# Moving both layer norms' sums and the read of the projection's banks to ScalarE, and the modulation to the first four units

## The chip, the cores and the metric

The kernel runs on one core of a Trainium2 chip. The metric is the device time of one execution in microseconds (us); the time given for a kernel is the median of several runs. A profiled execution shows every engine: TensorE (PE; its weight loads are PEld), VectorE (DVE), ScalarE (ACT), GpSimd (POOL) and SyncE (SP), which issues most DMAs.

## The reference

One transformer block with adaptive layer norm, B = 4 sequences of T = 1024 rows of D = 256 values:

```python
mod = (silu(c) @ wmod).reshape(4, 6, 1, 256)
sa, ca, ga, sb, cb, gb = mod[:, 0] ... mod[:, 5]        # shift, scale, gate for each half
ga, gb = sign(.) * maximum(abs(.), 0.25)
h = layernorm(x) * (1 + ca) + sa
x = x + ga * attention(h)     # a causal sum over time of values times phasors, 16 heads of 64, then @ Wo
h = layernorm(x) * (1 + cb) + sb
x = x + gb * moe(h)           # router, top 2 of 16 experts with a capacity, gate/up/silu/down
```

The attention has two kinds of heads sums: v times a fixed rotor table ("position") and v times the phasors of the keys ("assoc"); both are cumulative sums over t, turned back and divided by sqrt(t).

## The kernel before, in words

All engines run hand-written instruction lists with semaphores between them; an engine takes its list strictly in order. The attention half is a loop over 64 **units** (`NU`), u = 8g + cb: g is one of 8 **windows** of 512 rows (two per sequence: the first has w = 0, the second w = 1), cb one of 8 blocks of 128 channels. Each engine has its own copy of this loop, written in source order:

- PE, unit v: `turns_of_keys(v + 1)` into the single bank U (waits `r_done`, so for VectorE's `turns(v)`), `values(v)`, what `tp_uses(v)` puts into the shared bank TP, and `project_out(v - 4)`, which gathers a window's 8 blocks in banks WO and WO+1. PE's unit u + 1 therefore runs beside VectorE's unit u.
- VectorE, unit u: `turns(u + 1)`, `position_products`, `assoc_products`, `position_sums` (scans), `assoc_sums`, `assoc_probe`.
- ScalarE, unit u: `trigs(u + 1)`, the emptying of TP (`empty_bank`), `round_turns(u + 2)`, `copy_odd_values(u + 1)`, and where w = 0 `carry_sums(u)`.
- GpSimd, unit u: `pos_probe(u)` (1024 elements), `odd_products(u + 1)` (512), the adding DMA of `add_heads_of_kinds`, and `add_parts(u - 1)`, which makes the operand of `project_out`.

Once per window come the two layer norms and the end of the projection. In unit 4, VectorE's `read_heads(g - 1)` gates and scales the two WO banks in place (4 instructions) and adds them to the rows of x in `xr` (4 more); it then makes the second norm's statistics of `xr`. In unit 0 it makes the first norm's statistics of the next window in `xa`. GpSimd's `rstd` turns a variance into a factor and a shift; ScalarE's `ln_apply` applies them; PE transposes the result in units 4 and 5 (first norm, "ln1") and 7 and 0 (second norm, "ln2"). PE's first `project_out` of a window may only start when `x2_done` says that the banks were read.

The modulation vectors come from 8 products of 1.7 us on PE (`modulation_rows`) and one of small matmuls: four in units 0 to 2, the other five in units 6 to 9 and 11, through the bank TP, where each stands between a transposition of Wv (`transpose_wv`) and the next step. `even_fix` (32 matmuls) is in unit 10. VectorE's `finish_modulation` works on the vectors in units 3 to 6 (GA), 10 (CB1) and 11 to 14 (GB).

SyncE's queue per window: the next rows of x into `xa` (waits for the transpositions), then the store of x2, the load of `xr`, the zeroing of a part of y_scratch, the store of h2, and in window 1 all 16 DMAs of eight experts' gate and up weights; behind them in the queue comes the load of window 3's rows into `xa`, whose statistics VectorE makes in unit 16.

The second half (routing, 79 blocks of expert work, combining) follows the loop and begins at about 556 us.

## Time and profile before

| | us |
|---|---|
| median of 3 runs | 923.75 (921.38 to 928.25) |
| the profiled execution's own time | 919.88 |
| its span from first to last instruction | 918.0 |
| VectorE busy in the span | 640.1 (70%) |
| PE, GpSimd, ScalarE busy | 711.9, 598.2, 410.2 |
| granted TensorE clock, mean | 0.894 |

How to read it: 1.9 us of the profiled execution lie outside the span. Its time is 3.9 us under the median. The busy share is an average over stages of different kind, so what follows cuts the span into stages. In a timeline row the first number is the start, the second how long the row took; x4 merges four instructions one behind the other.

### The profile page before, as it was taken

Reading aid. Unit: us, or ns where it says so; the run is one execution under the profiler, and the core shown is the slowest. Engines: PE = TensorE matmul, PEld = TensorE weight load, DVE = VectorE, ACT = ScalarE, POOL = GpSimd, SP = SyncE. Lnnn points to the kernel's source line nnn. Section 1 sums busy time; section 2 is a strip of 40 time slices with the busy share of each in tenths; the row PEclk is TensorE's granted clock in tenths of the full one; section 3 lists DMA queues with packets and bytes.
Section 4 is the critical chain, followed back from the end, with each engine's and each line's share of the span. In section 5 each row is a group of like instructions: output and inputs, shape, how many; then the busy total and the mean of one; then the engine's idle time right before and its main releaser. Section 6 shows DMA issues by size and latency. Waiting matters only on the chain.

```text
span 918.0 us, 11766 instructions
## 1 busy us (share of the span) xinstructions
PE 711.9 (78%) x2530; PEld 432.9 (47%) x2531; DVE 640.1 (70%) x1220; ACT 410.2 (45%) x1024; POOL 598.2 (65%) x668
## 2 busy tenths in 40 slices
PE   3786688758988889888899763138999999999900
PEld 2343355435655456554565552124665665555500
DVE  3698669969999999999999967992222222222258
ACT  3773443536845568445674411242333333333342
POOL 6675456847887878878778641245777777778610
PEclk9888999979999999999999885558999999999965
DMA  5543223854643746437464348802222222222287
GB/s 143 193 78 69 46 46 69 234 155 93 183 92 91 184 93 183 90 77 192 102 161 91 77 131 286 286 18 89 89 80 86 86 82 86 77 86 85 72 298 267
DMA packets 67613, 113.54 MB, mean 124 GB/s; under 512 B 8880, under 2 KB 46768, under 8 KB 67568
## 3 DMA queue, kind: packets, MB, share of 16 engines
q0 software_dynamic: 16656, 53.75, 26.1%
q1 hardware_dynamic: 48800, 59.27, 18.9%
q8 instruction: 16, 0.26, 0.1%
q10 hardware_dynamic: 2112, 0.01, 0.1%
q14 instruction: 29, 0.24, 0.1%
HBM read 48.66 MB, written 31.33 MB: 87 GB/s over the span
## 4 chain that ended last, share of the span: by engine, by line
PE 38%; DVE 19%; POOL 15%; issue 11%; DMA 10%; ACT 3%; SPq 2%; DVEq 1%; POOLq 0%; ACTq 0%
PE ps L708 16%; PE ps L724 7%; DMA position_heads<-egu 6%; POOL position_heads L1444 5%; PE ps L520 4%; POOL egu L1436 3%; PE ps L596 3%; POOL head_parts L1458 3%; PE ps L605 3%; DVE egu L1099 2%; PE ps L700 2%; PE ps L716 2%; DVE ps L1108 2%; DVE trig L1321 2%; SPq L419 2%
## 5 line engine op out<-in xcount | busy, mean ns | idle before, releaser
L596 PE MATMUL ps<-egu,attention_weights 128*128 128x512 f32 x256 | 133.5, 647 | 44.7 <-DVE turns L1059 43.4
L1444 POOL TENSOR_TENSOR position_heads<-egu,rotor_tables 128x1024 f32<-128x1024 f32 x64 | 139.6, 2181 | 43.8 <-DVE egu L1099 38.9
L520 PE MATMUL ps<-attention_weights,head_parts 128*128 128x256 f32 x512 | 134.7, 411 | 31.0 <-DVE xr_and_h L1052 25.2
L708 PE MATMUL ps<-egu,xgT 128*128 x316 | 152.5, 605 | 2.5 <-issue 1.1
L1368 DVE TENSOR_TENSOR head_parts<-head_parts,ps 128x256 f32<-128x256 f32 x79 | 33.3, 421 | 145.4 <-ACT head_parts L954 145.4
L605 PE MATMUL ps<-egu,attention_weights 128*128 128x512 f32 x256 | 128.8, 628 | 0.0
L520 PEld LDWEIGHTS ps<-attention_weights,head_parts 128*128 128x128 f32 x512 | 102.2, 208 | 51.1 <-DVE xr_and_h L1052 27.4
L1436 POOL TENSOR_TENSOR egu<-egu,rotor_tables 128x512 f32<-128x512 f32 x64 | 78.4, 1225 | 57.4 <-ACT egu L806 45.7
L1458 POOL TENSOR_TENSOR head_parts<-position_heads 128x512 f32<-128x512 f32 x63 | 96.6, 1534 | 16.5 <-DMA position_heads<-egu 16.5
L1552 POOL DMA_INDIRECT y_scratch<-xr_and_h,row_indices x79 | 78.7, 996 | 26.0 <-issue 20.8
L954 ACT ACTIVATE head_parts<-ps 128x256 f32<-128x256 f32 x79 | 30.3, 383 | 142.9 <-PE ps L708 142.9
L1548 POOL DMA_INDIRECT xa<-h_scratch,row_indices x79 | 79.5, 1007 | 20.6 <-issue 14.7
L596 PEld LDWEIGHTS ps<-egu,attention_weights 128*128 128x128 f32 x256 | 49.9, 201 | 90.3 <-DVE turns L1059 44.8
L605 PEld LDWEIGHTS ps<-egu,attention_weights 128*128 128x128 f32 x256 | 53.3, 208 | 69.6 <-issue 66.7
L724 PE MATMUL ps<-rotor_tables,h2T 128*128 x316 | 81.5, 380 | 0.7 <-ACT h2T L958 0.7
L1120 DVE TENSOR_TENSOR egu<-ps,trig 128x1024 f32<-128x1024 f32 x64 | 77.8, 1215 | 1.2 <-DMA position_heads<-egu 0.5
L708 PEld LDWEIGHTS ps<-egu,xgT 128*128 128x128 f32 x316 | 54.4, 192 | 45.2 <-issue 45.0
L850 ACT ACTIVATE rounded_turns<-ps 128x512 f32<-128x512 f32 x64 | 37.7, 590 | 78.0 <-PE ps L596 78.0
L862 ACT ACTIVATE abs_turns<-turns 128x512 f32<-128x512 f32 x64 | 39.8, 622 | 64.4 <-DVE turns L1059 64.2
L1452 POOL DMA_DIRECT2D position_heads<-egu x63 | 55.7, 884 | 9.3 <-issue 5.1
L806 ACT ACTIVATE egu<-ps,gate_cols 128x256 f32<-128x256 f32 x64 | 30.3, 473 | 69.9 <-PE ps L605 69.9
L1364 DVE COPY xgT<-ps 128x256 f32<-128x256 f32 x79 | 33.5, 424 | 38.4 <-PE ps L700 38.4
(197 smaller groups left out, 1308.1 us busy)
## 6 DMA issues: line engine op xcount, KB each, us to landing
position_heads<-egu POOLq DMA_DIRECT2D x63, 512.0 KB, 4.6
y_scratch<-xgT SPq DMA_DIRECT2D x8, 1024.0 KB, 6.6
egu<-y_scratch SPq DMA_DIRECT2D x16, 512.0 KB, 7.9
xa<-in_L_attn_x_dram SPq DMA_DIRECT2D x8, 512.0 KB, 9.4
xr_and_h<-in_L_attn_x_dram SPq DMA_DIRECT2D x8, 512.0 KB, 4.4
x_scratch<-xr_and_h SPq DMA_DIRECT2D x8, 512.0 KB, 3.9
egu<-in_L_ffn_gate_w_dram SPq DMA_DIRECT2D x16, 256.0 KB, 6.5
egu<-in_L_ffn_up_w_dram SPq DMA_DIRECT2D x16, 256.0 KB, 6.9
```

Of the source, the lines that this page charges most:

```text
L520: last = nc.tensor.matmul(ps[:, WO + q // 2, (q % 2) * D:(q % 2 + 1) * D], mixed[:, u % 4, q * P:(q + 1) * P], wo[:, cb, :], start=(cb == ...
L596: last = nc.tensor.matmul(ps[:, U, :], wk[:, k, cb * P:(cb + 1) * P], hT[:, g % 2, k, :], start=(k == 0), stop=(k == KT - 1))
L605: last = nc.tensor.matmul(ps[:, V + u % 2, :], wv[:, k, cb * P:(cb + 1) * P], hT[:, g % 2, k, :], start=(k == 0), stop=(k == KT - 1))
L708: last = nc.tensor.matmul(ps[:, 2 + (s - 1) % 2, :], xgT[:, k, (s - 1) % 4, :], egu_v[:, ds(e, 1), k, :], start=(k == 0), stop=(k == KT - 1))
L724: last = nc.tensor.matmul(ps[:, 6 + (s - 3) % 2, 0:D], hidT[:, k, (s - 3) % 4, :], edn_v[:, ds(e, 1), k, :], start=(k == 0), stop=(k == KT ...
L1120: v.tensor_tensor(heads_a[:, s, :, :].rearrange("p r (par i) -> p r par i", par=2), pair(EA).unsqueeze(2).to_broadcast([P, 2, 2, HW]), tri ...
L1436: gp.tensor_tensor(odd_p[:, s, :, :], v_odd[:, s, :].unsqueeze(1).to_broadcast([P, 2, HW]), tab[:, cb, :, HW:WIN], ALU.mult).then_inc(odd_ ...
L1444: gp.tensor_tensor(heads_p[:, s, :, :].rearrange("p r (par i) -> p r par i", par=2), sums_p[:, s, :, :].unsqueeze(2).to_broadcast([P, 2, 2 ...
L1452: gp.dma_start(heads_p[:, u % 2, :, :], heads_a[:, u % 2, :, :], accum_op=ALU.add).then_inc(kinds_in[u % 2], 16)
L1458: gp.tensor_tensor(mixed[:, u % 4, :], heads_p[:, u % 2, 0, :], heads_p[:, u % 2, 1, :], ALU.add).then_inc(mixed_done, 1)
L1548: gp.indirect_dma_start(out=xg[:, s4, :], out_offset=None, in_=h2_d, in_offset=bass.IndirectOffsetOnAxis(ap=idxc[:, s4, 0:1], axis=0)).the ...
L1552: gp.indirect_dma_start(out=y_d, out_offset=bass.IndirectOffsetOnAxis(ap=idxc[:, s4, 1:2], axis=0), in_=ysb[:, s8, :], in_offset=None).the ...
```

## The change

The changed kernel does five things.

1. All modulation products run in units 0 to 3 (2, 2, 2 and 3 of them) in rotation through WO, WO+1 and TP. Units 6 to 9 keep only the transposition of Wv, and `even_fix` is cut into two halves in units 10 and 11. VectorE's CB1 step moves to unit 7, the four GB steps to behind the expert pipeline.
2. SyncE loads the rows of x for window g + 2 right behind the store of x2 in window g, and spreads the expert weights: 4 DMAs in each of windows 1 to 4.
3. ScalarE reads the projection: `read_rows(g - 1)` at the end of its unit 3 copies WO and WO+1, scaled, into `xn2`. PE's next projection waits for `rows_read`. VectorE's `add_rows(g - 1)`, behind `position_sums` of unit 4, is one multiplication by the gate and one addition of 1024 elements each, both with two inputs in SBUF.
4. ScalarE makes the statistics by accumulating outputs: sums of x in unit 0, squares in unit 1, sums of x2 in unit 4, squares in unit 5 (16 activations of 256 elements per window and 4 small ones). VectorE's `ln_sums`, `ln_mean_var` and `ln_var_eps` stay only for the first and the last window.
5. GpSimd's `rstd` moves from unit 0 to unit 2 (first norm) and from unit 4 to unit 6 (second norm); `ln_apply` from unit 1 to 3 and from unit 5 to 6. PE's transpositions stay in units 4, 5, 7 and 0.

```diff
-        MOD_STEP = {0: (0, 1), 1: (2,), 2: (3,)}
-        MOD_TP = {6: 4, 7: 5, 8: 6, 9: 7, 11: 2 * B}
+        MOD_STEP = {0: (0, 1), 1: (2, 3), 2: (4, 5), 3: (6, 7, 2 * B)}
+        MOD_BANK = (WO, WO + 1, TP)
+        FIX_AT = (10, 11)
...
@@ SyncE
                 else:
                     wait(sp, x2_done, g)
                     sp.dma_start(x2_w[...], rows(xr)).then_inc(x2_out, 16)
+                    if g + 2 < NG:
+                        next_rows(g + 2)
                     wait(sp, x2_out, 16 * g)
                     wait(sp, h2n_done, g)
                 sp.dma_start(rows(xr), x_v[:, b, w, :, :, :]).then_inc(xr_in, 16)
...
@@ PE, project_out
                 if cb == 0:
-                    wait(pe, x2_done, g)
+                    wait(pe, rows_read, g)
...
@@ ScalarE
+            def read_rows(g):
+                act.wait_ge(wo_done, CB * (g + 1))
+                wait(act, tp2_done, KT * g)
+                for q in range(Q):
+                    last = act.activation(xn2[:, q, :], ps[:, WO + q // 2, ...], ACT.Copy, scale=isq[...])
+                last.then_inc(rows_read, 1)
...
+            def squares_of_x(g, u):
+                act.wait_ge(sum1_done, 2 * g)
+                act.wait_ge(trig_done, u + 2)
+                for q in range(Q):
+                    wait(act, sq1_done, Q * (g - 1) + q)
+                    act.activation(a_t[...], xa[:, q, :], ACT.Square, bias=nm1[:, q:q + 1],
+                                   accum_out=su1[:, 1, q:q + 1]).then_inc(sq1_done, 1)
+                var_eps(su1, ve1, sq1_done, Q * g, var1a_done)
...
+                carry_sums(u)
+                if cb == 0 and g + 1 < NG:
+                    sums_of_x(g + 1)
                 if cb == 1 and g + 1 < NG:
+                    squares_of_x(g + 1, u)
+                if cb == 3 and g + 1 < NG:
                     ln_apply(xa, xa, rs1, sh1, rstd1_done, 2 * (g + 2), xn_done)
+                if cb == 3 and g:
+                    read_rows(g - 1)
+                if cb == 4 and g:
+                    sums_of_x2(g - 1)
                 if cb == 5 and g:
+                    squares_of_x2(g - 1)
+                if cb == 6 and g:
                     ln_apply(xn2, xr, rs2, sh2, rstd2_done, 2 * g, h2n_done)
-                carry_sums(u)
...
@@ VectorE
+            def add_rows(g):
+                b = g // NW
+                dve.wait_ge(rows_read, g + 1)
+                v.tensor_tensor(xn2, xn2, modr[:, b, GA, :].unsqueeze(1).to_broadcast([P, Q, D]), ALU.mult).then_inc(gated_rows, 1)
+                dve.wait_ge(gated_rows, g + 1)
+                dve.wait_ge(xr_in, 16 * (g + 1))
+                v.tensor_tensor(xr, xr, xn2, ALU.add).then_inc(x2_done, 1)
...
@@ GpSimd
-                if cb == 0 and g + 1 < NG:
-                    rstd(var1_done, rs1, sh1, ve1, nm1, g + 2, rstd1_done)
-                if cb == 4 and g:
-                    rstd(var2_done, rs2, sh2, ve2, nm2, g, rstd2_done)
+                if cb == 2 and g + 1 < NG:
+                    rstd(var1a_done, g + 1, rs1, sh1, ve1, nm1, g + 2, rstd1_done)
+                if cb == 6 and g:
+                    rstd(var2a_done, g, rs2, sh2, ve2, nm2, g, rstd2_done)
```

The order of instructions at three places, first ScalarE from its unit 12 (cb = 4 of window 1) to the start of unit 14, before (L791 is `ln_apply` on `xr`, L850 `round_turns`, L806 `copy_odd_values`, L862 to L870 `trigs`, L783 the emptying of TP):

```order
L783 ACTIVATE egu<-ps,mod_cols 128x512
L850 ACTIVATE rounded_turns<-ps 128x512
L806 ACTIVATE egu<-ps,gate_cols 128x256
L862 ACTIVATE abs_turns<-turns 128x512
L863 ACTIVATE trig<-turns 128x2x256
L866 ACTIVATE trig<-trig_carry 128x2
L870 ACTIVATE trig<-abs_turns 128x2x256
L783 ACTIVATE egu<-ps,mod_cols 128x512
L850 ACTIVATE rounded_turns<-ps 128x512
L806 ACTIVATE egu<-ps,gate_cols 128x256
L791 ACTIVATE egu<-xr_and_h,shift,rstd 128x256 x4
L862 ACTIVATE abs_turns<-turns 128x512
```

And the same engine now, from the end of its unit 11 to the start of unit 13 (L908 is `read_rows`, L944 and L915 `sums_of_x2`):

```order
L809 ACTIVATE egu<-ps,gate_cols 128x256
L794 ACTIVATE xa<-xa,shift,rstd 128x256 x4
L908 ACTIVATE egu<-ps,inv_sqrt_t 128x256 x4
L865 ACTIVATE abs_turns<-turns 128x512
L866 ACTIVATE trig<-turns 128x2x256
L869 ACTIVATE trig<-trig_carry 128x2
L873 ACTIVATE trig<-abs_turns 128x2x256
L786 ACTIVATE egu<-ps,mod_cols 128x512
L851 ACTIVATE rounded_turns<-ps 128x512
L809 ACTIVATE egu<-ps,gate_cols 128x256
L944 ACTIVATE egu,sums<-xr_and_h 128x256 x4
L915 ACTIVATE neg_mean<-sums 128x4
```

Eight activations now stand between `copy_odd_values` of unit 11 and the `trigs` of unit 12, where none stood, and the sums stand behind those of unit 12.

GpSimd in units 12 and 13 before, with what each row waits for:

```order
L1436 TENSOR_TENSOR egu<-egu,rotor_tables 128x512 [waits spos_done,vcopy_done]
L1425 TENSOR_TENSOR rstd<-var_eps,minus_half 128x4 [waits var2_done]
L1427 TENSOR_TENSOR shift<-neg_mean,rstd 128x4 [waits rstd2_done]
L1452 DMA position_heads<-egu 128x1024 [waits fassoc_done,fpos_done]
L1458 TENSOR_TENSOR head_parts<-position_heads 128x512 [waits wo_done,kinds_added1]
L1444 TENSOR_TENSOR position_heads<-egu,rotor_tables 128x1024 [waits mixed_done,spos_done]
```

GpSimd now, in unit 14:

```order
L1510 TENSOR_TENSOR position_heads<-egu,rotor_tables 128x1024 [waits mixed_done,spos_done]
L1502 TENSOR_TENSOR egu<-egu,rotor_tables 128x512 [waits spos_done,vcopy_done]
L1491 TENSOR_TENSOR rstd<-var_eps,minus_half 128x4 [waits var2a_done]
L1493 TENSOR_TENSOR shift<-neg_mean,rstd 128x4 [waits rstd2_done]
L1518 DMA position_heads<-egu 128x1024 [waits fassoc_done,fpos_done]
```

The pair `rstd`, `shift` of the second norm has moved from behind unit 12's `odd_products` to behind unit 14's.

PE around the second norm's transposition, unit 31 (cb = 7 of window 3), the same before and now but for line numbers; the row of L534 is what waits for `ln_apply` (`h2n_done`):

```order
L599 MATMUL ps<-egu,attention_weights 128x512 [waits r_done,hT_done]
L599 MATMUL ps<-egu,attention_weights 128x512
L608 MATMUL ps<-egu,attention_weights 128x512 [waits dassoc_done]
L608 MATMUL ps<-egu,attention_weights 128x512
L534 MATMUL ps<-ident,egu 128x128 [waits h2n_done,lg_copied]
L534 MATMUL ps<-ident,egu 128x128 x3
L526 MATMUL ps<-attention_weights,head_parts 128x256 [waits mixed_done]
L526 MATMUL ps<-attention_weights,head_parts 128x256 x3
L599 MATMUL ps<-egu,attention_weights 128x512 [waits r_done]
```

Behind the waiting transposition stand a projection and the keys of the next unit but one of VectorE's (L599).

## Rows read from the trace of the kernel before

**Rows 1.** Windows view: units 0 to 5, 6 to 11, 12 to 19, 20 to 59.

```profile
28.08:80.72 52.64, 40.19 (x94) 18.42 (x92) 47.32 (x79) 36.45 (x93) 35.68 (x27) 0.87 0.41 102
80.72:147.09 66.37, 53.23 (x179) 33.38 (x180) 45.33 (x70) 26.38 (x66) 33.28 (x26) 0.95 0.25 48
147.09:217.85 70.76, 52.29 (x166) 29.96 (x164) 61.50 (x109) 33.23 (x79) 48.94 (x36) 0.90 0.60 156
217.85:506.68 288.83, 255.02 (x879) 156.89 (x877) 283.06 (x511) 169.81 (x422) 229.93 (x179) 0.95 0.53 126
```

**Rows 2.** Waits of the whole span: who waited for whom, us in total, times, longest.

```profile
DVE turns L1059 <- ACT rounded_turns L850: 19.6, 8, 3.9
DVE bn_stats L1025 <- DMA xa<-in_L_attn_x_dram: 9.9, 2, 8.3
```

**Rows 3.** Timeline of VectorE, window 4 from unit 4, to window 5's unit 1.

```profile
333.73 0.68 DVE L1059 SCALAR_TENSOR_TENSOR turns<-rounded_turns,ps 128x512 f32<-128x512 f32 x1
334.32 1.66 DVE L1048 SCALAR_TENSOR_TENSOR ps<-ps,inv_sqrt_t,mod_rows 128x256 f32<-128x256 f32 x4
335.89 1.40 DVE L1052 TENSOR_TENSOR xr_and_h<-ps,xr_and_h 128x256 f32<-128x256 f32 x4
...
340.37 1.37 DVE L1025 BATCH_NORM_STATS2 bn_stats<-xr_and_h 128x6 f32<-128x256 f32 x4
...
344.57 0.68 DVE L1059 SCALAR_TENSOR_TENSOR turns<-rounded_turns,ps 128x512 f32<-128x512 f32 x1
...
363.62 0.68 DVE L1059 SCALAR_TENSOR_TENSOR turns<-rounded_turns,ps 128x512 f32<-128x512 f32 x1
...
372.81 0.68 DVE L1059 SCALAR_TENSOR_TENSOR turns<-rounded_turns,ps 128x512 f32<-128x512 f32 x1
```

**Rows 4.** Timeline of PE there: project_out of unit 4.

```profile
337.35 3.68 PE L520 MATMUL ps<-attention_weights,head_parts 128*128 128x256 f32 x8 [3.34 <-DVE xr_and_h L1052]
```

**Rows 5.** Timeline of ScalarE there: copy_odd_values, round_turns, ln_apply.

```profile
333.61 0.47 ACT L806 ACTIVATE egu<-ps,gate_cols 128x256 f32<-128x256 f32 x1 [1.12 <-PE ps L605]
...
342.78 0.60 ACT L850 ACTIVATE rounded_turns<-ps 128x512 f32<-128x512 f32 x1 [5.22 <-PE ps L596]
...
350.47 2.07 ACT L791 ACTIVATE egu<-xr_and_h,shift,rstd 128x256 f32<-128x256 f32 x4
```

**Rows 6.** Timeline of GpSimd there: pos_probe, odd_products, rstd, shift.

```profile
340.53 2.18 POOL L1444 TENSOR_TENSOR position_heads<-egu,rotor_tables 128x1024 f32<-128x1024 f32 x1 [3.07 <-DVE egu L1099]
345.05 1.18 POOL L1436 TENSOR_TENSOR egu<-egu,rotor_tables 128x512 f32<-128x512 f32 x1 [2.34 <-ACT egu L806]
346.19 1.02 POOL L1425 TENSOR_TENSOR rstd<-var_eps,minus_half 128x4 f32<-128x4 f32 x1
347.29 0.20 POOL L1427 TENSOR_TENSOR shift<-neg_mean,rstd 128x4 f32<-128x4 f32 x1
```

**Rows 7.** Timeline of GpSimd around 172 us.

```profile
171.02 2.18 POOL L1444 TENSOR_TENSOR position_heads<-egu,rotor_tables 128x1024 f32<-128x1024 f32 x1 [1.21 <-DVE egu L1099]
173.16 2.17 POOL L1436 TENSOR_TENSOR egu<-egu,rotor_tables 128x512 f32<-128x512 f32 x1
```

**Rows 8.** Timeline of VectorE there, the last GB step (two SBUF inputs).

```profile
172.15 2.14 DVE L1185 SCALAR_TENSOR_TENSOR mod_rows<-h2T,mod_rows 128x1024 f32<-128x1024 f32 x1
```

**Rows 9.** Timeline of VectorE, the start of unit 8.

```profile
103.14 0.69 DVE L1059 SCALAR_TENSOR_TENSOR turns<-rounded_turns,ps 128x512 f32<-128x512 f32 x1 [3.94 <-ACT rounded_turns L850]
```

**Rows 10.** Timeline of PE: modulation and projection in a unit; even_fix.

```profile
96.98 1.98 PE L497 MATMUL ps<-egu 128*128 128x512 f32 x4 [3.75 <-ACT attention_weights L819]
98.80 1.89 PE L520 MATMUL ps<-attention_weights,head_parts 128*128 128x256 f32 x8
...
126.97 7.07 PE L543 MATMUL ps<-attention_weights 128*128 128x256 f32 x32
```

**Rows 11.** Timeline of PE in the unit after its longest idle time.

```profile
198.81 3.78 PE L596 MATMUL ps<-egu,attention_weights 128*128 128x512 f32 x4 [9.57 <-DVE turns L1059]
202.38 2.82 PE L605 MATMUL ps<-egu,attention_weights 128*128 128x512 f32 x4
```

156 lines of the change are left out of this document (87 added, 69 removed).

## The prediction, made before the changed kernel ran

> **What bounds the kernel now.** I cut the span at starts of `turns`, since VectorE's unit u begins with `turns(u + 1)`. In a row of the windows view [rows 1] stand the stretch, its length, the busy time of PE, PEld, VectorE, ScalarE and GpSimd, then the granted clock. In units 20 to 59 VectorE is busy for 283.06 of 288.83 us: it is the bound, and a window costs 57.8 us. In units 12 to 19 the length is 70.76 with VectorE busy for 61.50, and in units 6 to 11 66.37 with 45.33: here it waits. The list of waits says for whom [rows 2]: 19.6 us for ScalarE's `round_turns` (5 of the 8 times in units 7 to 11), and once 8.3 us for the rows of x, which lay behind 16 weight DMAs in SyncE's queue.
>
> A plain unit is (363.62 - 344.57) / 3 = 6.35 us [rows 3], 6.4 where it reads a carry. Unit 4 is 344.57 - 333.73 = 10.84 us, unit 0 is 372.81 - 363.62 = 9.19. So a window has 4.5 us of extra work in one and 2.8 in the other. But VectorE is not bound alone there: PE idled 3.34 us for `x2_done` and then took 3.68 us for a projection that takes 1.7 at the clock's upper level [rows 4, 10], and `round_turns` came at 342.78 [rows 5], only 1.2 us before VectorE wanted it. An engine faster by more than that meets the chain PE, ScalarE, VectorE.
>
> **The change part by part.** S is the start of a VectorE unit.
>
> *Units 0 to 5.* VectorE loses 1.75 us of statistics in unit 0. ScalarE gains in units 0 to 3 the sums (4 x 0.4 and one small, 1.6), the squares (4 x 0.5, each waiting for the one before, and one small, 2.5), 4 more bank copies at 0.5, and loses nothing. It has 3.5 us of idle time in unit 0 for it. PE has 3.5 to 4 us idle in each of units 1 to 3 for 1.7, 1.7 and 5.3 us of products. Followed engine by engine: unit 1 starts 1.7 us earlier, unit 3 2.5, unit 6 at 78.3 instead of 80.72. **-2.4 us**; ends of this: -4 (ScalarE hidden throughout) and +2 (its unit 1 late).
>
> *Units 6 to 11.* Now TP goes PE, ScalarE, PE, ScalarE in each unit: PE idles 3.75 us between Wv's transposition and the modulation [rows 10], and VectorE in turn 3.94 us for `round_turns` [rows 9], and 1.0 to 1.3 for the next copy. With the modulation gone PE has 1.7 + 1.7 + 0.4 + 1.7 = 5.6 us in units 6 to 9, less than VectorE's 6.4. VectorE: unit 6 8.3 (2.0 of `finish_modulation`), unit 7 7.9 (CB1 comes here), units 8, 9, 10 6.4 each. `even_fix` is 7.07 us whole [rows 10], so 3.5 us in each of PE's units 10 and 11: 8.7 and, with the fix's own use in the projection (1.7), 10.4 us. PE's 10 is absorbed; through its 11, `turns` of VectorE's unit 12 is 3.3 us late, unit 11 is 9.7. Sum 45.1 against 66.4: **-21.3 us** (ends -24, all of `even_fix` hidden, and -15, one more wait per unit of 1 us).
>
> *Units 12 to 19, what goes.* The three GB steps here (the last is the 2.14 us of [rows 8]) took 5.0 us, some 4.8 of it in VectorE's way; they move behind the pipeline of experts, where VectorE waits for the last scattered rows and the reload, over 10 us, against 4 us of steps: nothing. The wait of 8.3 us for x goes, since the rows are asked for in unit 13, ahead of the weights. The weights now come 1 MB per window in windows 1 to 4 next to 2 MB of other traffic; the burst of before had 2.5 MB and cost VectorE at most 1 us. I take 0, ends 0 and 2 us in each of four windows.
>
> *Unit 4 of a window.* Of VectorE goes 334.32 to 337.22, 2.9 us [rows 3], and 1.7 us of statistics. What comes are two instructions of 1024 elements with both inputs in SBUF. No such pair runs in the loop; the nearest row is the GB step at 172.15 [rows 8]. GpSimd's `pos_probe` held until 173.2; the GB step, 1.1 us of work, ended only at 174.29; and GpSimd's `odd_products` [rows 7], begun at 173.16, took 2.17 us instead of the 1.18 [rows 6]. So such a step and a GpSimd step on SBUF take turns, whole. Here the gate step starts at S + 3.8 (340.37 less 333.73 less 2.9), right behind the scans that also release `pos_probe` (0.1 us later [rows 6]). It runs first, to S + 4.9; then `pos_probe`, dispatched and waiting, takes its 2.15 us while VectorE still waits for its own semaphore; the addition ends at S + 8.15, `assoc_sums` and `assoc_probe` at S + 10.65. Without this collision it would be S + 8.5. The trace has no case of a gap between two such steps; I take 10.65, as waiting instructions started at once in both cases of [rows 7, 8]. The Trainium skill, "SBUF — State Buffer", § Who interferes with whom, calls the shared ports an exclusive lock which goes by issue order; by that rule it is 10.65 also, by shared throughput it would be some 9.5. So unit 4 gives **-0.2 us** of the 4.6 that leave VectorE.
>
> *PE in unit 4.* ScalarE has `copy_odd_values` done at about S - 1.4 when PE is on time; `carry_sums` (1.2, w = 0), `ln_apply` 2.07 [rows 5] and `read_rows`, 4 x 0.38 after the overlapped 0.47 of [rows 5], end at S + 2.2 (w = 1) or 3.4. PE's projection then runs at the clock's lower level, 3.5 us, keys 1.8: `round_turns` at S + 8 to 9.3, hidden by 10.65. It becomes the bound if the collision does not come.
>
> *Unit 7 of a window.* Here is a new wait. The second norm's statistics are two units later, and `rstd` is behind GpSimd's unit 6. Let S be the start of VectorE's unit 6: scans end at S + 3.8, `pos_probe` at 6.0, `odd_products` 7.15, `rstd` and `shift` 8.5 (2.18, 1.18, 1.02, 0.20 and gaps [rows 6]); `ln_apply` 10.6 [rows 5]. PE's unit 7 runs beside this same unit and reaches the transposition at S + 4.2 to 5.8. Before, `ln_apply` ended 9 us earlier, so nobody waited. Queued behind it: transposition 0.44, projection 1.73, keys 1.72, then `round_turns` 0.6 and VectorE: S + 15.2 at the upper clock level. PE has idled about 5 us by then; after 9.57 us idle it took 3.57 + 2.65 us for work of 3.44 [rows 11], 2.8 us more. So unit 8 starts at S + 18.1 instead of 12.8: **+5.3 us per window** (ends 2.4, clock kept, and 6).
>
> *The other units.* Unit 0 falls from 9.19 to 6.4 (**-2.8**). ScalarE in its fullest units, 0, 1, 4 and 5, has 7.2 to 7.4 us of work where w = 0, over 6.4, but the next unit is light; followed through, `round_turns` comes 1.0 to 1.7 us ahead of need. The accumulating output has no row: I take the price of a plain activation, 0.3 to 0.5 us, and bound it by 0.3 and by twice a plain one, 0.8.
>
> So a window is 10.65 + 18.1 + 5 x 6.4 = 60.75 us. Units 12 to 19: 61.1 against 70.76, **-9.7**. Units 20 to 59: 5 x 60.75 = 303.75 against 288.83, **+14.9**. To the last projection: unit 4 as above, and PE's unit 63 waits like a unit 7, mostly beside the chain of the last heads: **+0.7**. The rest is the same.
>
> Sum: -2.4 - 21.3 - 9.7 + 14.9 + 0.7 = -17.8. The profiled 919.88 becomes 902, the median of 923.75, 3.9 above it, 906.
>
> **The rivals.**
> *The windows shrink after all.* If the addition takes the ports before `pos_probe` and PE keeps its clock through unit 7, a window loses 1.5 (then bound by PE's chain) and 2.8 us more: 56.4 us, below 57.8. For six windows -26: 880. For it: VectorE is busy for 98% of these units, and 7.3 us per window leave it. Against it: both rows of waiting above, and the cold 3.68 us after only 3.34 us of idle time.
> *The weights keep the queue.* The 8.3 us are not gone but paid as 2 us in each of windows 1 to 4, by GpSimd's adding DMA landing late: +8, 914.
> *ScalarE becomes the bound, and the kernel slower.* Place: units 0, 1, 4, 5 of each window, 16 accumulating activations. From 0.4 us extra each, `round_turns` is late in every window. At 0.4 (twice a plain one) 6.4 us less the 1.7 of slack in two places: +3.0 per window in six windows, 924. It is slower than before by over 1% from about 0.7 us each: 11.2 - 3.4 = 7.8 per window, 953. "ScalarE: Activation LUTs" of the Trainium skill, § Rules for kernel authors, tells to keep additions and multiplications on VectorE, not ScalarE, which speaks against this change. By its own figures for one activation (186 ns and 0.83 ns per element, an estimate of 0.40 us here) no time is lost; what an accumulating output costs it doesn't state. As a mechanism of this kernel the rule is this rival.
>
> **How the numbers follow.** My forecast, 895 to 914: 0.48. The windows shrink, 872 to 895: 0.27. The weights keep the queue: 0.12. ScalarE: 0.13, half of it slower by over 1%. Ends of the first two cases are combined from the bounds above: 874 below (collision and clock both favourable), 920 above (the weights at 2 us, units 6 to 11 at -15, or ScalarE's price at 0.8 in part). 1% of 923.75 is 9.2 us, about what a measurement of this kernel can tell. Under 914.5: the forecast, the first rival and half of the second, 0.80. Within 1%: 0.13. Slower: 0.07.
>
> **What would show it.** Right: no `bn_stats` wait for x; starts of `turns` 7 to 11 6.4 to 8 us apart with unit 11 at 9 to 10; the two new VectorE rows at 1.1 and 3.2 us or so; GpSimd's `rstd` some 2 us into unit 7; PE idle for 4 to 6 us ahead of the ln2 transposition of each unit 7, and VectorE waiting there for `round_turns` about 5 us. Wrong: windows of 55 to 57 us (no wait in unit 7), or accumulating activations well over 0.6 us and VectorE waiting for ScalarE in units 1, 2, 5 and 6.

## The result and the profile after

| | before | after |
|---|---|---|
| median (12 runs each) | 924.01 us (920.70 to 928.41) | 917.05 us (914.17 to 918.61) |
| profiled execution, its span | 919.88, 918.0 | 917.49, 915.8 |
| VectorE, ScalarE busy | 640.1, 410.2 | 624.2, 477.0 |
| granted clock, mean | 0.894 | 0.889 |

The ratio is 0.9915, 95% interval 0.9899 to 0.9932: the change gains 7 us, within the 1% that I called no change. I had predicted 906, a gain of 17.8, at 80% a gain over 1%. VectorE has 16 us less work and the kernel is 7 us faster; the experiments show that this is a gain of 36 us in one place and a loss of 29 in another.

The windows view of the changed kernel, cut at the same four stages as [rows 1]. Columns: stretch, length, busy time and count of PE, PEld, VectorE, ScalarE, GpSimd, granted clock, DMA share, GB/s.

```profile
29.74:81.35 51.61, 46.63 (x136) 23.66 (x134) 45.17 (x69) 42.57 (x117) 34.98 (x26) 0.97 0.38 93
81.35:126.81 45.46, 41.11 (x138) 25.48 (x139) 41.55 (x59) 26.39 (x74) 34.08 (x25) 0.96 0.37 70
126.81:188.66 61.85, 50.95 (x163) 30.42 (x161) 55.09 (x79) 43.18 (x122) 45.92 (x36) 0.92 0.53 125
188.66:503.50 314.84, 266.05 (x880) 164.26 (x880) 276.66 (x391) 215.24 (x608) 235.91 (x180) 0.91 0.53 126
```

The reader is to see two things. Units 6 to 11 fell from 66.37 to 45.46 us. And units 20 to 59, the five windows, grew from 288.83 to 314.84 although VectorE lost 6.4 us of work in them: it is idle for 38 us, and PE works 11 us longer on nearly the same count of products, at a clock of 0.91 instead of 0.95.

The list of waits says for whom (who, for whom: us in total, times, longest):

```profile
PE ps L534 <- ACT egu L794: 41.7, 7, 7.6
...
DVE turns L1135 <- ACT rounded_turns L851: 41.0, 11, 6.6
...
PE ps L534 <- ACT xa L794: 23.0, 7, 3.8
...
ACT egu L794 <- POOL shift L1493: 19.1, 7, 4.9
...
DVE ps L1152 <- ACT egu L809: 11.3, 16, 1.0
```

Against [rows 2], the wait of 8.3 us of `bn_stats` for x is gone (one of 1.9 us is left), and a chain stands in its place, once per window: VectorE for `round_turns`, PE for the second norm's `ln_apply` (L794 on `egu`, where `xn2` lies), ScalarE for GpSimd's `shift`. Here it is in window 4 (w = 0), timeline of GpSimd in its unit 6: `pos_probe`, `odd_products`, `rstd`, `shift`.

```profile
336.28 2.19 POOL L1510 TENSOR_TENSOR position_heads<-egu,rotor_tables 128x1024 f32<-128x1024 f32 x1 [0.22 <-DVE egu L1175]
339.70 1.19 POOL L1502 TENSOR_TENSOR egu<-egu,rotor_tables 128x512 f32<-128x512 f32 x1 [1.23 <-ACT egu L809]
340.85 1.03 POOL L1491 TENSOR_TENSOR rstd<-var_eps,minus_half 128x4 f32<-128x4 f32 x1
341.96 0.20 POOL L1493 TENSOR_TENSOR shift<-neg_mean,rstd 128x4 f32<-128x4 f32 x1
```

ScalarE behind it (`ln_apply`, then `round_turns` of the next unit):

```profile
342.19 2.08 ACT L794 ACTIVATE egu<-xr_and_h,shift,rstd 128x256 f32<-128x256 f32 x4 [1.41 <-POOL shift L1493]
...
351.51 0.60 ACT L851 ACTIVATE rounded_turns<-ps 128x512 f32<-128x512 f32 x1 [4.80 <-PE ps L599]
```

PE's unit 7 (transposition, projection, keys):

```profile
344.41 1.09 PE L534 MATMUL ps<-ident,egu 128*128 128x128 f32 x4 [5.30 <-ACT egu L794]
345.29 3.62 PE L526 MATMUL ps<-attention_weights,head_parts 128*128 128x256 f32 x8
348.71 2.77 PE L599 MATMUL ps<-egu,attention_weights 128*128 128x512 f32 x4
```

And VectorE, which starts its next unit 13.51 us after the one before (338.63):

```profile
338.63 0.68 DVE L1135 SCALAR_TENSOR_TENSOR turns<-rounded_turns,ps 128x512 f32<-128x512 f32 x1
...
352.14 0.69 DVE L1135 SCALAR_TENSOR_TENSOR turns<-rounded_turns,ps 128x512 f32<-128x512 f32 x1 [6.62 <-ACT rounded_turns L851]
353.84 0.76 DVE L1152 SCALAR_TENSOR_TENSOR ps<-ps,gate_cols,rotor_tables 128x512 f32<-128x512 f32 x1 [1.00 <-ACT egu L809]
```

Unit 4 of the same window on VectorE, where [rows 3] had 334.32 to 337.22 and the statistics: the gate step, then the addition.

```profile
318.08 1.67 DVE L1126 TENSOR_TENSOR egu<-egu,mod_rows 128x1024 f32<-128x1024 f32 x1 [0.15 <-ACT egu L908]
319.78 3.08 DVE L1129 TENSOR_TENSOR xr_and_h<-xr_and_h,egu 128x1024 f32<-128x1024 f32 x1
```

GpSimd's `pos_probe` beside it, 2.99 us instead of 2.19:

```profile
318.80 2.99 POOL L1510 TENSOR_TENSOR position_heads<-egu,rotor_tables 128x1024 f32<-128x1024 f32 x1
```

### The profile page after: what moved, and what is told of

It is laid out like the page before. It is cut to its first block, busy times and chain, and to the rows that moved or that the text cites. A ratio compares the mean times of both kernels' runs of the same rounds, so it can differ in the third digit from the quotient of the medians.

```text
span 915.8 us, 11881 instructions
## 1 busy us (share of the span) xinstructions
PE 716.4 (78%) x2530; PEld 438.1 (48%) x2531; DVE 624.2 (68%) x1038; ACT 477.0 (52%) x1305; POOL 607.0 (66%) x668
## 4 chain that ended last, share of the span: by engine, by line
PE 50%; DVE 15%; POOL 11%; issue 10%; ACT 9%; DMA 3%; DVEq 1%; SPq 0%; POOLq 0%; ACTq 0%
PE ps L711 15%; PE ps L526 7%; PE ps L727 7%; PE ps L599 6%; PE ps L608 6%; POOL position_heads L1510 5%; POOL egu L1502 3%; DVE egu L1175 2%; PE ps L703 2%; PE ps L719 2%; DVE trig L1384 2%; DVE egu L1161 2%; ACT xa L794 1%; DVE ps L1160 1%; PE ps L523 1%
## 5 line engine op out<-in xcount | busy, mean ns | idle before, releaser
L1510 POOL TENSOR_TENSOR position_heads<-egu,rotor_tables 128x1024 f32<-128x1024 f32 x64 | 145.9, 2280 | 36.3 <-DVE egu L1175 32.8
L526 PE MATMUL ps<-attention_weights,head_parts 128*128 128x256 f32 x512 | 144.8, 434 | 5.0 <-ACT egu L908 5.0
L599 PE MATMUL ps<-egu,attention_weights 128*128 128x512 f32 x256 | 131.3, 638 | 10.2 <-DVE turns L1135 8.8
L608 PE MATMUL ps<-egu,attention_weights 128*128 128x512 f32 x256 | 121.4, 597 | 0.0
L526 PEld LDWEIGHTS ps<-attention_weights,head_parts 128*128 128x128 f32 x512 | 108.4, 221 | 24.4 <-ACT egu L908 7.7
L1524 POOL TENSOR_TENSOR head_parts<-position_heads 128x512 f32<-128x512 f32 x63 | 99.9, 1585 | 0.4 <-DMA position_heads<-egu 0.4
L599 PEld LDWEIGHTS ps<-egu,attention_weights 128*128 128x128 f32 x256 | 52.0, 208 | 56.7 <-issue 39.3
L711 PEld LDWEIGHTS ps<-egu,xgT 128*128 128x128 f32 x316 | 54.4, 192 | 45.7 <-issue 45.3
L1135 DVE SCALAR_TENSOR_TENSOR turns<-rounded_turns,ps 128x512 f32<-128x512 f32 x64 | 43.4, 679 | 41.0 <-ACT rounded_turns L851 41.0
```

Source lines behind the costliest of these rows:

```text
L526: last = nc.tensor.matmul(ps[:, WO + q // 2, (q % 2) * D:(q % 2 + 1) * D], mixed[:, u % 4, q * P:(q + 1) * P], wo[:, cb, :], start=(cb == ...
L599: last = nc.tensor.matmul(ps[:, U, :], wk[:, k, cb * P:(cb + 1) * P], hT[:, g % 2, k, :], start=(k == 0), stop=(k == KT - 1))
L608: last = nc.tensor.matmul(ps[:, V + u % 2, :], wv[:, k, cb * P:(cb + 1) * P], hT[:, g % 2, k, :], start=(k == 0), stop=(k == KT - 1))
L711: last = nc.tensor.matmul(ps[:, 2 + (s - 1) % 2, :], xgT[:, k, (s - 1) % 4, :], egu_v[:, ds(e, 1), k, :], start=(k == 0), stop=(k == KT - 1))
L1510: gp.tensor_tensor(heads_p[:, s, :, :].rearrange("p r (par i) -> p r par i", par=2), sums_p[:, s, :, :].unsqueeze(2).to_broadcast([P, 2, 2 ...
L1524: gp.tensor_tensor(mixed[:, u % 4, :], heads_p[:, u % 2, 0, :], heads_p[:, u % 2, 1, :], ALU.add).then_inc(mixed_done, 1)
```

## The experiments

My theory: the statistics on ScalarE come too late for the second norm, and PE's transposition in unit 7 makes everybody wait for it, at half clock afterwards. The rivals: reading the banks on ScalarE is what costs; ScalarE's added work is the bound; the windows grew because of the transfers. Each verdict below rests on the median of 4 to 8 executions plus the profile of one of them, with the kernel before beside it on the same chip (922.8 to 924.4 us). Not all kernels ran on the same chip: where two of them are compared in us, their ratios to the kernel before give differences that lie up to 2.6 us off. The diffs are shortened, with comments of mine. Unit lengths are differences of the starts of VectorE's `turns` in the profiled execution.

### What each part is worth

**parts12** leaves statistics and `read_heads` on VectorE as before and keeps only the early modulation and the queue's order:

```diff
@@ of the changed kernel, VectorE
+                if cb == 4 and g:
+                    read_heads(g - 1)
...
-                    add_rows(g - 1)
+                    ln_sums(xr, g - 1, ln2_chain)      # and ln_sums(xa) in unit 0
@@ PE: wait x2_done, ScalarE: no read_rows, no sums, ln_apply in units 1 and 5, GpSimd: rstd in units 0 and 4
```

> The kernel before with only two parts of the change: the modulation products in units 0 to 3 (and the two halves of even_fix, the GB steps at the end), and the rows of x asked for ahead of the weights. Norm statistics and the reading of the projection's banks stay on VectorE as before. Theory (these two parts made all of the gain): units 6 to 11 take 45 us instead of 66, units 12 to 19 58 instead of 70.8, units 20 to 59 288.8 as before, so 33 us less than before, 889 to 893. Rival (the windows of the changed kernel are longer because weights and rows now share the queue, not because of the norms): units 20 to 59 take 300 us or more here too, 903 or more.

Measured 888.38 us, ratio 0.9622 (0.9575 to 0.9669), 35.6 us less than before. Its stages:

```profile
27.91:79.48 51.57, 44.22 (x134) 22.38 (x132) 47.44 (x79) 38.29 (x99) 36.37 (x27) 1.00 0.42 105
79.48:128.20 48.72, 42.81 (x138) 26.05 (x139) 43.24 (x70) 23.95 (x60) 33.82 (x25) 0.93 0.34 65
128.20:186.23 58.03, 50.39 (x167) 29.59 (x165) 56.82 (x104) 34.07 (x83) 46.31 (x37) 0.97 0.57 137
186.23:473.32 287.09, 250.35 (x876) 154.40 (x876) 283.18 (x511) 169.17 (x418) 229.03 (x179) 0.96 0.58 138
```

The windows take 287.09 us, as before or a little less, although the weights are spread over windows 1 to 4: the transfers cost nothing that shows. So the change as a whole throws away 28.7 us that two of its parts had gained.

**mod_only** puts the queue's order back as well, so that only the early modulation stays:

```diff
@@ of parts12, SyncE, in each window
+                if g + 1 < NG:
+                    next_rows(g + 1)
...
-                    if g + 2 < NG:
-                        next_rows(g + 2)
...
-                if 1 <= g <= 4:       # two experts in each
+                if g == 1:            # all eight experts
```

> The kernel with two parts (888.4 us), and one of the two undone: SyncE's queue again asks for the rows of x of a window only behind what stands ahead of them in the kernel before, all 32 weight transfers of 8 experts at once in window 1. The modulation stays early. Theory (the wait of 8.3 us of VectorE for the rows of x was a cost of its own): bn_stats of one window waits again for a transfer, 6 to 10 us, the whole 894 to 899. Rival (that wait only stood in the shadow of the stalled units 6 to 11 and is absorbed without them, or the spread weights cost as much): 886 to 890.

Measured 906.18 us, ratio 0.9808 (0.9782 to 0.9833). Its VectorE, unit 16:

```profile
162.55 1.27 DVE L1157 TENSOR_TENSOR_SCAN egu<-ps,egu 128x256 f32<-128x256 f32 x2 [1.01 <-issue]
175.46 1.41 DVE L1074 BATCH_NORM_STATS2 bn_stats<-xa 128x6 f32<-128x256 f32 x4 [11.65 <-DMA xa<-in_L_attn_x_dram]
```

and SyncE's queue there, the first and the last of the 16 rows of weight transfers, then x:

```profile
148.97 0.41 SPq L420 DMA_DIRECT2D egu<-in_L_ffn_gate_w_dram  x1
...
164.25 2.93 SPq L420 DMA_DIRECT2D egu<-in_L_ffn_up_w_dram  x1
167.22 0.61 SPq L394 DMA_DIRECT2D xa<-in_L_attn_x_dram  x1
```

The order in the queue is worth 17.8 us, twice the 8.3 of [rows 2] and more than either theory said. Once units 6 to 11 are short, VectorE comes to unit 16 22.9 us earlier (158.88 against 181.76) and the rows only 18.4 us earlier (175.46 against 193.85): of the 20.81 us of unit 16, 11.65 are this wait. In parts12 the unit takes 9.10. Another 3.4 us lie in the windows (290.5 against 287.1). The early modulation by itself is worth the rest, 18 us.

**stats_only** and **read_only** add one of the two remaining parts each. The first keeps the statistics on ScalarE, with `read_heads` on VectorE; the second `read_rows` and `add_rows`, with `ln_sums` on VectorE.

```diff
@@ stats_only, of the changed kernel
-                if cb == 3 and g:
-                    read_rows(g - 1)      # ScalarE
...
-                    add_rows(g - 1)       # VectorE; read_heads(g - 1) at the start of unit 4
@@ read_only, of the changed kernel
-                    sums_of_x, squares_of_x, sums_of_x2, squares_of_x2      # ScalarE; ln_sums on VectorE
```

> The changed kernel with one part undone: VectorE reads, gates and adds the projection's banks in PSUM as before (read_heads at the start of unit 4); the statistics of both norms stay on ScalarE, rstd in GpSimd's units 2 and 6. Theory (the late second norm makes the wait in unit 7): unit 4 takes 9.2 us, units 7 still 11 to 13.5, a window 60 to 62 us, the whole 903 to 915. Rival (reading the banks on ScalarE is what makes PE and ScalarE late, in unit 4 and from there on to unit 7): units 7 at 6.4 to 8, windows of 54.5 to 56 us, 865 to 875.

> The changed kernel with the statistics of both norms back on VectorE, in units 0 and 4 as before; ScalarE reads the projection's banks and VectorE gates and adds in SBUF. Theory (the reading alone costs little, the late statistics make unit 7's wait): no wait in unit 7, unit 4 12.3 us (10.65 with the collision and 1.7 of statistics), unit 0 8.6 to 9.2, a window 59.5, the whole 898 to 905, that is 10 to 16 above the kernel with neither part (888.4). Rival (reading on ScalarE takes 2.9 us from VectorE and gives back 2.2): a window as before or shorter, 57, the whole 883 to 889.

Measured 918.61 us (ratio 0.9942, 0.9923 to 0.9962) and 895.60 us (0.9701, 0.9678 to 0.9724). Over parts12 the statistics alone cost 30.2 us, the reading alone 7.2. The two don't add up: both together cost 28.7, so on top of the late statistics the reading costs nothing. With the statistics on ScalarE and the banks read by VectorE, units 7 take 13.4 us (w = 0) and 11.3 (w = 1), and PE waits as it did:

```profile
343.26 1.09 PE L534 MATMUL ps<-ident,egu 128*128 128x128 f32 x4 [5.29 <-ACT egu L794]
344.14 3.62 PE L526 MATMUL ps<-attention_weights,head_parts 128*128 128x256 f32 x8
```

The wait belongs to the statistics with the later `rstd` and `ln_apply` that come with them (parts 4 and 5 of the change, which no run takes apart), and reading the banks is not its cause. In read_only unit 7 takes 6.3 to 7 us, unit 4 12.33 (expected 12.3) and unit 0 8.0; units 20 to 59 take 291.66 us, 58.3 per window. I had given 59.5.

### The wait in unit 7, and the clock behind it

**transp_later** moves only PE's use of the bank:

```diff
-            if cb == 7 and g >= 1:
+            if cb == 7 and g == NG - 1:
                 found.append(("ln2", g - 1, 0))
-            if cb == 0 and g >= 2:
-                found.append(("ln2", g - 2, 1))
-            if cb in (1, 2) and g >= 2:
-                found.append(("back", g - 2, cb - 1))
+            if cb in (0, 1) and g >= 2:
+                found.append(("ln2", g - 2, cb))
+            if cb in (2, 3) and g >= 2:
+                found.append(("back", g - 2, cb - 2))
```

> The changed kernel with one edit: the second norm's two transpositions stand in units 0 and 1 of the next window instead of 7 and 0, the rows brought back in units 2 and 3. Theory (PE's unit 7 stalls behind ln_apply, then runs at the clock's lower level): the excess of units 15, 23, 31, 39, 47, 55 and of the unit after each (5.4, 8.0, 6.1, 8.2, 6.3, 6.3 us over 6.4 and 6.3) goes, 40 us, so about 877 us, windows of 56 us, no idle PE of 3 us or more ahead of this transposition. Rival (ScalarE's and GpSimd's added work is what costs, the transposition only shows it): the wait turns up in unit 0 or 1 instead and the time stays at 910 to 917. Between: ScalarE late in units 0 and 1, which now hold four copies and eight accumulating activations, +1 us per window, 885.

Measured 883.93 us, ratio 0.9571 (0.9545 to 0.9598): 33 us for an edit that removes no work. Of the wait in the list (7 times, 41.7 us) one in the last window is left, 6.2 us, where the edit moves nothing; units 7 fell from 11.5 to 13.5 us to 6.5 to 7.9. It is 7 us short of the 40 expected, and the trace of ScalarE says why. It still waits for `shift` in unit 6, and the wait stands ahead of the sines and `round_turns` of the next unit:

```profile
326.22 2.08 ACT L794 ACTIVATE egu<-xr_and_h,shift,rstd 128x256 f32<-128x256 f32 x4 [1.42 <-POOL shift L1493]
...
329.95 0.58 ACT L851 ACTIVATE rounded_turns<-ps 128x512 f32<-128x512 f32 x1
```

VectorE waited 1.01 us for that `round_turns` (at 330.56). Units 4 with w = 0 also took 11.5 to 11.8 us instead of 11.2.

**keep_warm** leaves the wait where it is and gives PE four more products in it:

```diff
                     elif what[0] == "ln2":
+                        if what[2] == 0:
+                            for _ in range(4):
+                                nc.tensor.matmul(ps[:, TP, :], wk[:, 0, 0:P], hT[:, (what[1] + 1) % 2, 0, :],
+                                                 start=True, stop=True)
                         wait(pe, h2n_done, what[1] + 1)
```

> The changed kernel, where PE does four more products of 128x512 (into the bank that it is about to transpose into, never read) ahead of its wait for the second norm's ln_apply in unit 7. Their result is overwritten; they only keep PE busy through most of the wait. Theory (half of the excess of unit 7 is the clock's lower level after the wait): the projection behind the transposition takes 1.8 us instead of 3.6, the keys 1.8 instead of 2.8, unit 7 falls by 2 to 2.8 us in seven windows, 898 to 904 us. Rival (only the wait for ln_apply counts, and the four products add to it): unit 7 stays at 11.6 to 13.4, 917 to 922.

Measured 902.52 us, ratio 0.9786 (0.9761 to 0.9811): 14.5 us less, with 28 products more. PE of window 4 (L580 are the four added products, each two records; L526 the projection, L603 the keys):

```profile
330.31 3.60 PE L580 MATMUL ps<-egu,attention_weights 128*128 128x512 f32 x8
335.69 0.66 PE L534 MATMUL ps<-ident,egu 128*128 128x128 f32 x4 [1.77 <-ACT egu L798]
336.18 1.89 PE L526 MATMUL ps<-attention_weights,head_parts 128*128 128x256 f32 x8
337.91 1.88 PE L603 MATMUL ps<-egu,attention_weights 128*128 128x512 f32 x4
```

The same projection took 3.62 us behind 5.30 us of idle time, and takes 1.89 behind 1.77; the keys 2.77 and 1.88. The windows view of the two projections, the changed kernel's and then this one's (the granted clock is the third number from the end):

```profile
345.30:348.90 3.60, 3.60 (x10) 2.88 (x10) 0.22 (x1) 1.42 (x5) 1.68 (x1) 0.50 0.99 232
```

```profile
336.20:338.00 1.80, 1.80 (x11) 1.59 (x10) 0.69 (x1) 1.80 (x5) 1.80 (x1) 1.00 1.14 182
```

The first is the clock's level of 1.2 GHz, the second that of 2.4. Units 7 of windows 2 to 6 take 9.3 to 10.5 us against 11.5 to 13.5, 11.8 us less in all. (The profiled execution also reached unit 0 1.7 us earlier, on code that is the same, so the windows are the better measure than the whole.) In these five windows unit 7 and the unit 0 behind it fell by 30.7 us in transp_later, and by 11.8 here: that much is the lower clock, the rest is the wait itself. Unit 0 stays at 7.4 to 7.5 us with the clock kept, so its excess is not the clock's.

### Unit 4, and what stands in the way of VectorE's new steps

**add_later** puts the addition of `add_rows` behind `assoc_sums`:

```diff
                 if cb == 4 and g:
-                    add_rows(g - 1)
+                    add_rows(g - 1)       # the gate step only
                 assoc_sums(u)
+                if cb == 4 and g:
+                    add_to_x(g - 1)       # the addition, x2_done
```

> The changed kernel with one edit: in unit 4 the addition to x stands behind assoc_sums, so that pos_probe has its turn at the ports beside the scans. Theory (the addition waits 2 us for pos_probe): the row of the addition falls from 3.08 to about 1.1 us and unit 4 from 10.7 and 11.2 us to 9.2, or to 9.6 to 10.2 where PE's late keys bound it; 0.5 to 1.5 us in each of 7 windows, 907 to 913 us. Rival (unit 4 is set by PE's chain, not by the ports): the row shrinks and the unit does not, 917. Rival 2 (sums of the second norm on ScalarE come later and hold round_turns of unit 6): 917 to 922.

Measured 914.45 us, ratio 0.9911 (0.9879 to 0.9943), 2.6 us less than the changed kernel by the medians and 0.4 by the ratios; the intervals overlap, so by time alone this is inconclusive. Its rows aren't: in VectorE's window 4

```profile
318.31 1.27 DVE L1187 TENSOR_TENSOR_SCAN ps<-ps,egu 128x256 f32<-128x256 f32 x2
...
319.69 1.82 DVE L1132 TENSOR_TENSOR xr_and_h<-xr_and_h,egu 128x1024 f32<-128x1024 f32 x1
```

the addition takes 1.82 us instead of 3.08, and unit 4 falls by 0.7 to 1.4 us. Part of it is taken back in unit 5: 7.39, 6.54, 6.93, 7.52 and 7.39 us in windows 2 to 6, against 6.4 to 7.1, and units 7 of windows 3 and 6 take 12.4 and 13.1 against 11.5 and 11.6. PE still idles 3.8 us ahead of the first norm's transposition in unit 4, and VectorE waits for what PE makes behind it. **moves_add_early** asks the same question without that (next to **three_moves**, below):

> As the kernel with three moves (871.4 us), with the addition back directly behind the gate step, as in the changed kernel. PE and ScalarE are then in time in unit 4, and only the place of the addition differs. Theory (the addition waits for pos_probe at the shared ports, and that costs where PE's chain isn't late): the addition's row takes 3.1 us again against 1.8, unit 4 takes 10.6 to 10.7 us in all windows against 9.3 to 10.2, 5 to 9 us more, 876 to 881. Rival (the collision only fills time that VectorE would wait anyway): unit 4 as with three moves, 870 to 873.

Measured 884.76 us, ratio 0.9604 (0.9580 to 0.9628), against 871.35 for the same kernel with the addition later. 13.4 us, more than expected: unit 4 takes 1.4 us longer in every one of the seven windows (11.63 against 10.23 in window 4), 9.9 in all, and units 31, 47 and 55 take 7.6 to 7.7 against 6.5 to 6.6. Another 2.8 us lie behind unit 60, and only 0.75 of them, a wait for `copy_odd_values` in unit 62, could be placed. So the place of the addition is worth at most 3 us while something else is late, and 10 to 13 when nothing is. The reverse holds too: without it, the two moves on ScalarE that three_moves adds to transp_later gain nothing (884.76 against 883.93). Either limit of unit 4 hides the other.

### The rest of the way

**combined** (transpositions of both norms one unit later, and the addition) and **combined_read_first** (also `read_rows` ahead of the first norm's `ln_apply`):

```diff
@@ of transp_later with the addition behind assoc_sums
-            if cb in (4, 5) and g + 1 < NG:
-                found.append(("ln1", g + 1, cb - 4))
+            lead = 5 if g else 4          # the router's use in unit 4
+            if cb in (lead, lead + 1) and g + 1 < NG:
+                found.append(("ln1", g + 1, cb - lead))
```

> The changed kernel with three edits: second norm's transpositions in units 0 and 1, first norm's in 5 and 6 instead of 4 and 5 (router in 4), the addition behind assoc_sums. Theory (three separate waits, each by its own amount): no PE idle time over 2 us ahead of a transposition, unit 4 9.3 to 9.9 us instead of 10.7 to 11.8, units 7 and 0 6.4 to 7, a window 54.5 us against 57.1 with the first edit alone, 866 to 873 us. Rival (unit 4 is set by ScalarE, whose ln_apply and read_rows stand in one unit): unit 4 stays at 10.3 to 11, 878 to 884.

> As the one with three edits, and read_rows stands ahead of the first norm's ln_apply on ScalarE, both behind carry_sums of unit 3. Theory (PE's projection of unit 4 waits for read_rows, and then VectorE for the keys): rows_read comes 2 us earlier, unit 4 9.2 us in all windows, 2 to 5 us less than with three edits, 864 to 870. Rival (rows_read is then early and something else on VectorE or GpSimd sets unit 4): the same time as with three edits, within 2 us.

Measured 909.53 us (0.9846, 0.9823 to 0.9870) and 892.49 us (0.9673, 0.9650 to 0.9696). Both are slower than transp_later, against every theory that I had given. The cause is read from PE's timeline of combined: the next window's first keys, already in unit 7, need the second copy of the rows (L787), which I had moved to unit 6, where ScalarE comes to it only at 337.37, behind the squares of x2 and the next sines.

```profile
332.15 1.89 PE L527 MATMUL ps<-attention_weights,head_parts 128*128 128x256 f32 x8
338.18 3.78 PE L600 MATMUL ps<-egu,attention_weights 128*128 128x512 f32 x4 [4.14 <-ACT egu L787]
```

I had made the same mistake again that the change makes: moved a step by one unit and not asked who stands behind it. It has the same signature, a wait of 4 us and the next products at 3.78 us. No run changes this place alone; three_moves, which leaves the copy where it was, has no such wait.

**three_moves** leaves the first norm's transpositions in units 4 and 5 and moves its `ln_apply` up instead; **four_moves** does the same for the second norm.

```diff
@@ three_moves, ScalarE
                 save_carries(u)
+                if cb == 3 and g + 1 < NG:
+                    ln_apply(xa, xa, rs1, sh1, rstd1_done, 2 * (g + 2), xn_done)
...
                     copy_odd_values(u + 1)
+                if cb == 3 and g:
+                    read_rows(g - 1)
                 carry_sums(u)
@@ four_moves, also
+                if cb == 7 and 0 < g < NG - 1:
+                    ln_apply(xn2, xr, rs2, sh2, rstd2_done, 2 * g, h2n_done)
```

> The changed kernel, second norm's transpositions one unit later, the addition behind assoc_sums, and on ScalarE in unit 3 the first norm's ln_apply directly behind the sines (ahead of round_turns) and read_rows directly behind copy_odd_values. The first norm's transpositions stay in units 4 and 5, since one unit later the keys of the next window waited up to 4.1 us for hT. Theory (PE's idle time in unit 4 is for ln_apply and read_rows at the end of ScalarE's unit 3): no PE idle over 1.5 us in unit 4, unit 4 9.2 to 9.5 in all windows, a window 55.2 us, 868 to 874. Rival (ln_apply ahead of round_turns makes the latter late in unit 3): unit 4 or 5 keeps 1 us or more of it, 876 to 882.

> As the one before, and the second norm's ln_apply stands in ScalarE's unit 7 behind the sines instead of at the end of its unit 6, where ScalarE waited 1.42 us for shift and held up round_turns of the next unit. Theory: unit 7 of the windows with w = 0 falls from 7.4 to 7.9 us to 6.5, four times 1 to 1.2 us, 864 to 870, 4 us less than with three moves. Rival (the transposition in unit 0 then waits for it instead): unit 0 7.4 or more, no difference to three moves.

Measured 871.35 us (0.9435, 0.9408 to 0.9462) and 870.97 us (0.9419, 0.9381 to 0.9457). Units 20 to 59 of three_moves:

```profile
181.72:456.30 274.58, 250.12 (x878) 148.46 (x876) 270.42 (x392) 212.70 (x606) 238.20 (x180) 0.99 0.61 145
```

A window is 54.9 us, VectorE is busy for 98% of it again, the clock is at 0.99, and ScalarE does 213 us in 275 and is hardly waited for. This kernel does the changed kernel's work and beats it by 45.7 us and the kernel before by 53. Unit 4 was expected at 9.2 to 9.5 us in all windows; it takes 9.6 where w = 1 and 10.2 where w = 0, with PE idle for 1.64 us ahead of the projection in windows 2 to 6: where w = 0, the rival's microsecond is there. The fourth move brought nothing that can be measured: units 7 had 6.5 to 6.7 us already and got 6.3 to 6.4, and units 2 and 4 of some windows give some of it back (window 3: 6.66 instead of 6.42, and 9.80 instead of 9.56).

## Why the prediction was wrong

Point by point, by the terms of its sum, in the two profiled executions:

| term | predicted | measured |
|---|---|---|
| start of unit 0 | 0 | +1.7 |
| units 0 to 5 | -2.4 | -1.0 |
| units 6 to 11 | -21.3 | -20.9 |
| units 12 to 19 | -9.7 | -8.9 |
| units 20 to 59 | +14.9 | +26.0 |
| behind unit 59 | +0.7 | +1.0 |
| sum | -17.8 | -2.1 |

The step that failed is the price of the wait behind unit 7: I let it end with that unit, and unit 0 of the next window costs 1.1 us more each time. Next to it the wait itself was 0.6 us per window too small. Both are worked out below. Of the 15.7 us between the sums, 11.1 lie in units 20 to 59.

(The medians differ by 7.0, since the profiled execution of before lies 4.1 us under its median and that of after 0.4 above.)

*Units 6 to 11.* Right, 45.46 us against 45.1: units 8 to 10 take 6.4 us, unit 11 10.30 (I had 9.7).

*Units 12 to 19, and the transfers.* Right, 61.85 against 61.1, and the spread weights cost nothing (parts12). That the rows of x are worth 17.8 us, not 8.3, did not show in the sum, because I worked from the state with both parts. The terms that I gave for a window add up to 60.75 us for these eight units, not to the 61.1 that I wrote; it moves nothing.

*Unit 4.* The collision was foreseen as it came: the addition takes 3.08 us (I had 3.2), `pos_probe` 2.99, and unit 4 with w = 1 10.68 (10.65). With w = 0 it is 11.24. I had the gate step at 1.1 us; it takes 1.20, and 1.67 in windows 2, 4 and 6, where it is 0.15 us late for `read_rows` and then finds GpSimd's `add_parts` running, which also reads SBUF (it ends at 318.66, and the gate step 1.09 us later):

```profile
317.10 1.56 POOL L1524 TENSOR_TENSOR head_parts<-position_heads 128x512 f32<-128x512 f32 x1
```

I took ScalarE's later `read_rows` as hidden; there PE's projection takes 3.78 us and the keys 2.63, and in window 4 VectorE waits 0.68 us for `copy_odd_values` in unit 5, which takes 7.05. The Trainium skill, "SBUF — State Buffer", § Who interferes with whom, says that a VectorE instruction with two SBUF inputs contends with a GpSimd instruction that reads SBUF and that issue order decides who waits. The trace agrees: the addition takes 3.08 us where `pos_probe` was issued ahead of it (318.80 against 319.78), and 1.82 in add_later, where `pos_probe` is running already and ends at 320.44, 0.75 us after the addition's start.

*Unit 7, right in its mechanism and too small.* The chain itself, link by link, is what ran, and transp_later shows that it is the cause. In window 3 it came within 0.2 us, and not by luck, since the links fit too: `shift` is done at S + 8.6 (predicted 8.5), `ln_apply` at 10.7 (10.6), and unit 8, the next window's unit 0, starts at S + 17.96 (287.93 - 269.97), predicted 18.1. In window 4 it is S + 19.8. The link that I had wrong there is GpSimd's: `odd_products` had to wait 1.23 us for `copy_odd_values`, which ScalarE makes later in that window. I had let it start right behind `pos_probe`. `shift` is done at S + 9.8 instead of 8.5, and everything behind it moves. Over the five windows units 6 and 7 take 93.5 us, I had 90.5: 3 of the 11 us.

*Unit 0, the step that failed.* I had it at 6.4 us, since the statistics go. It takes 7.36 to 7.54 in windows 2 to 7, behind each wait, and 6.41 in window 1, where there is none. PE comes out of the wait with no lead, so `copy_odd_values` isn't ready either and VectorE waits 1.00 us for it (353.84 above). Without a wait in unit 7 it is 6.3 to 6.4, in transp_later and three_moves alike; with the wait and the upper clock (keep_warm) it stays at 7.4 to 7.5. Five times 1.1 us: 5.3 of the 11. I had ended the wait's price at the unit in which it stands. Unit 4 brings another 1.8, unit 5 1.6; units 1 to 3, at 6.26 instead of 6.4 in some windows, take 0.7 back.

*Units 0 to 5.* VectorE's units 0, 2 and 3 are 1.03, 0.74 and 0.66 us shorter: unit 1 starts 1.0 us earlier, measured from unit 0 (I had 1.7), and unit 3 1.6 (2.5). Unit 5 takes 8.92 us instead of 7.69, which I had not seen: parts12, without the norms' move, and three_moves, with the first norm's `ln_apply` earlier, both have 7.7 there. In three_moves that gains nothing, as its units 3 and 4 take 8.25 and 9.80 instead of 7.05 and 9.42. That VectorE reaches unit 0 1.7 us later isn't the edited code: PE's second keys took 3.78 us in this execution and 1.98 in that of keep_warm, whose code is the same there, and which reached unit 0 at 28.05. Which of the two an execution gets stays open.

*Slips in the working.* The products of a unit (1.7 + 1.7 + 0.4 + 1.7) are 5.5 us, not 5.6, and `read_heads` ends at 337.29 by [rows 3], not 337.22; neither moves a term.

*The rival of ScalarE.* "ScalarE: Activation LUTs" of the Trainium skill, § Rules for kernel authors, tells to leave additions and multiplications to VectorE. As a price of the instruction the trace doesn't bear it out: a sum of 256 elements costs 0.40 us and a square 0.50, and in three_moves ScalarE's additional 43 us (212.70 against 169.17 in the windows) are all but hidden: VectorE is busy for 98% of them, and in the whole loop it waits for `round_turns` 10.5 us instead of 41.0. What it cost was where these steps stood.

## What to carry to other kernels

When a step is moved later, follow who needs its result, and what is queued behind that waiter on its engine, until someone has slack, and price the unit behind the wait too: the lead that engines had is gone there. A wait on PE costs twice if the clock falls in it (here 12 of the 31 us in units 7 and 0), so look for the idle time and the next product's duration as a pair; here one edit to the place of a transposition was worth more than the whole change. Test the parts apart before judging a change as a whole: two of these gained 36 us and two lost 29, and the two that lost gained 17 once their steps stood in the right places.
